# Tokens sorted by expert group: 13 routed units per pair of sequences in place of 24

### What is the reference?

```python
flat = layernorm(x.reshape(S, 128))
out_shared = swiglu(flat @ shared_in_w.T) @ shared_out_w.T + shared_out_b
g_idx = argmax(flat @ group_gate_w.T + group_bias, axis=-1)          # one of 2 groups
e_sel = (flat @ expert_gate_w.T)[the 4 experts of group g_idx] + expert_bias
topv, topi = top_k(softmax(e_sel), 2)
topv = topv / (topv.sum(-1) + 1e-8)
h_expert = swiglu(flat @ expert_in_w.T)                               # 256 wide, the same for all experts
routed = cnt @ expert_out_bias                                        # cnt: 1 for each chosen expert
for e in range(8):
    routed += comb[:, e:e+1] * (h_expert @ expert_out_weight[e].T)    # comb: 0 for experts not chosen
return x + out_shared + routed
```

### What was edited?

The gates now count, for each token of a pair, the tokens of the second group ahead of it (a masked reduction on VectorE and two matmuls), which gives each token a place: those of the first group from the front, those of the second from the back. GpSimd writes each tile's rows (normed token, gate values, number of its output row, residual) to these places of a buffer in HBM with an indirect transfer, 12 a pair; the sync engine reads them back in sorted order, the first part for the experts, the residual later. C begins with four steps that transpose the sorted tokens and scale them; routing and weights are worked out again from the sorted rows. An expert unit is now one of 12 tiles with the matrices of its one group, chosen by an offset that TensorE reads into a register; the one tile in which the groups meet gets a thirteenth unit for the second group (at place 2), whose operands ScalarE copies from an offset read into a register. Results are added in a buffer, and GpSimd writes them to the output rows with 12 indirect transfers a pair in place of four direct stores. The last two tokens of each sequence have output rows past the bound, and are left out. Buffers are laid out anew: three pairs' kept tokens become two, and the hidden parts of C share rooms. C has 45 units and four first steps in place of 56, B has seven more steps, and the order string is new. The core of the diff:

```diff
-EXPERT_UNITS = 2 * NT * 2
+
+EXPERT_UNITS = 2 * NT + 1
+MIXED = 2
...
+GATES, PLACE, HELD = D, D + NG, D + NG + 2
+ROW = HELD + D
+TOKENS = 2 * SEQ
+OUT_ROWS = NSEQ * OUT_LEN
...
+        def sorted_tile(n):
+
+
+            u = n - HIDDEN_UNITS - SHARED_UNITS
+            return u if 0 <= u < MIXED else u - 1 if u > MIXED else None
...
-            def store(p):
...
+            def load_tokens(p):
+                if p == 0:
+
+                    sp.wait_ge(*after("n3_ready", 1, 4))
+                else:
+                    sp.wait_ge(*after("pe_fs", p, 0))
+                    sp.wait_ge(*after("route", p, 0))
+                sp.wait_ge(*after("scattered", p, 2 * NT * 16))
+                src = by_group[p].rearrange("(t p) n -> p t n", p=TOK)
+                for s in range(2):
+                    sp.dma_start(tokens[0:TOK, s * NT:(s + 1) * NT, :],
+                                 src[:, s * NT:(s + 1) * NT, 0:PLACE + 2]).then_inc(S["sorted_in"], 16)
+
+            def load_residuals(p):
+                sp.wait_ge(*after("scattered", p, 2 * NT * 16))
+                if p:
+                    sp.wait_ge(stored, p * STORES)
+                src = by_group[p].rearrange("(t p) n -> p t n", p=TOK)
+                for s in range(2):
+                    sp.dma_start(result[0:TOK, s * NT:(s + 1) * NT, :],
+                                 src[:, s * NT:(s + 1) * NT, PLACE:ROW]).then_inc(S["sorted_rows"], 16)
...
+                    if name[:2] == "go":
+                        i = int(name[2:])
+                        if i == 0:
+                            pool.wait_ge(*after("ids", p, 1))
+                            pool.wait_ge(*after("rank", p, 8))
+                        for t in (2 * i, 2 * i + 1):
+                            nc.gpsimd.indirect_dma_start(
+                                by_group[p], bass.IndirectOffsetOnAxis(
+                                    ap=places[0:TOK, t:t + 1].bitcast(mybir.dt.uint32), axis=0),
+                                rows_room[0:TOK, t, :], None).then_inc(S["scattered"], 16)
...
+                    t = sorted_tile(n)
+                    if t is not None and t % TPC == TPC - 1:
+                        c = t // TPC
+                        pool.wait_ge(*after("acc", p, 4 * (t + 2)))
+                        dst = result[0:TOK, c * TPC:(c + 1) * TPC, 2:D + 2]
+                        TT(dst, dst, acc2[0:TOK, c % 2 * TPC:(c % 2 + 1) * TPC, :], ALU.add).then_inc(S["chunk_done"], 1)
+                        pool.wait_ge(*after("chunk_done", p, c + 1))
+                        for i in range(c * TPC, (c + 1) * TPC):
+                            nc.gpsimd.indirect_dma_start(
+                                out_rows, bass.IndirectOffsetOnAxis(
+                                    ap=result[0:TOK, i, 0:1].bitcast(mybir.dt.uint32), axis=0),
+                                result[0:TOK, i, 2:D + 2], None, bounds_check=OUT_ROWS - 1,
+                                oob_is_err=False).then_inc(stored, 16)
...
+                pe.wait_ge(*after("rank", p, 3))
+                mm(PS[0:TOK, 4, 0:2 * NT + 1], w("ones", p=TOK), seconds[0:TOK, :], start=True, stop=False)
+                mm(PS[0:TOK, 4, 0:2 * NT], w("tri", p=TOK), in_second[0:TOK, :], start=False,
+                   stop=True).then_inc(S["pe_rank"], 1)
...
+                def back(c):
+
+                    if c == 0:
+                        if p == 0:
+
+                            pe.wait_ge(*after("n3_ready", 1, 4))
+                        else:
+                            pe.wait_ge(*after("acc", p, 0))
+                        pe.wait_ge(*after("sorted_in", p, 32))
+                    if c >= 2:
+                        pe.wait_ge(*after("fs_ready", p, c - 1))
+                    for j in range(TPC):
+                        last = nc.tensor.transpose(PS[:, 6 + c % 2, tile(j)], tokens[0:TOK, c * TPC + j, 0:D],
+                                                   w("ident", 0, TOK, TOK))
+                    last.then_inc(S["pe_fs"], 1)
...
                 def expert(n):
-                    s, i, half = expert_unit(n)
-                    if i == 0 and half == 0:
-                        pe.wait_ge(*after("low_ready", p, (s + 1) * 2 * len(PARTS)))
-                    before = n - HIDDEN_UNITS - SHARED_UNITS
-                    if before >= 2:
-                        pe.wait_ge(*after("acc", p, EG * (before - 1)))
-                    elif half:
+                    t = sorted_tile(n)
+                    u = n - HIDDEN_UNITS - SHARED_UNITS
+                    if u == 0:
+                        pe.wait_ge(*after("low_ready", p, 4 * len(PARTS)))
+                        pe.wait_ge(*after("offsets", p, 1))
+                    if u == MIXED:
+                        pe.wait_ge(*after("mixed_ready", p, 4))
+                        group = BANK
+                    else:
+                        group = pe.value_load(offsets[p % 2][0:1, t:t + 1], min_val=0, max_val=BANK)
+                    if u >= 2:
+                        pe.wait_ge(*after("acc", p, EG * (u - 1)))
+                    elif u:
                         pe.wait_ge(*after("shared_added", p, 4))
-                    dst = PS[0:TOK, 6 + half, :]
+                    dst = PS[0:TOK, 6 + u % 2, :]
                     for hh in range(2):
-                        col = hh * EXP * D + half * BANK
-                        hi, lo = h_hi[s][hh][:, tile(i)], h_lo[s][hh][:, tile(i)]
-                        mm(dst, hi, part("expert_out", 0, col, col + BANK), start=hh == 0, stop=False)
-                        mm(dst, hi, part("expert_out", 1, col, col + BANK), start=False, stop=False)
-                        last = mm(dst, lo, part("expert_out", 0, col, col + BANK), start=False, stop=hh == 1)
+                        col = SPLIT["expert_out"][0] + hh * EXP * D
+                        if u == MIXED:
+                            hi, lo = (mixed[:, tile(2 * hh + i)] for i in range(2))
+                        else:
+                            hi, lo = h_hi_room[hh][:, tile(t)], h_lo_room[hh][:, tile(t)]
+                        high, low = (t[:, bass.ds(group + col, BANK)] for t in (w_hi, w_lo))
+                        mm(dst, hi, high, start=hh == 0, stop=False)
+                        mm(dst, hi, low, start=False, stop=False)
+                        last = mm(dst, lo, high, start=False, stop=hh == 1)
                     last.then_inc(S["pe_exp"], 1)
...
+                        at_col = act.value_load(offsets[p % 2][0:1, 2 * NT:2 * NT + 1], min_val=0,
+                                                max_val=(2 * NT - 1) * TOK)
+                        for i, t in enumerate((h_hi_room[0], h_lo_room[0], h_hi_room[1], h_lo_room[1])):
+                            A(mixed[:, tile(i)], t[:, bass.ds(at_col, TOK)], ACT.Identity).then_inc(S["mixed_ready"], 1)
...
+                rank_step(1, V.tensor_tensor(in_second[0:TOK, :], rows_room[0:TOK, :, GATES + 1],
+                                             rows_room[0:TOK, :, GATES], ALU.is_gt))
+                rank_step(2, V.tensor_tensor(counted[0:TOK, :, :], earlier_tiles[0:TOK, :, :],
+                                             in_second[0:TOK, :].unsqueeze(1).broadcast_to([TOK, 2 * NT + 1, 2 * NT]),
+                                             ALU.mult))
+                V.tensor_reduce(seconds[0:TOK, :], counted[0:TOK, :, :], AX.X, ALU.add).then_inc(S["rank"], 1)
...
+                V.tensor_tensor(place_first[0:TOK, :], index[0:TOK, :], counts, ALU.subtract).then_inc(S["rank"], 1)
+                rank_step(5, V.tensor_scalar(end[0:TOK, :], PS[0:TOK, 4, 2 * NT:2 * NT + 1], -1.0, TOKENS - 1.0,
+                                             ALU.mult, ALU.add))
+                rank_step(6, V.scalar_tensor_tensor(place_diff[0:TOK, :], counts, end[0:TOK, 0:1], place_first[0:TOK, :],
+                                                    ALU.add, ALU.subtract))
+                rank_step(7, V.tensor_tensor(place_diff[0:TOK, :], place_diff[0:TOK, :], in_second[0:TOK, :], ALU.mult))
+                V.tensor_tensor(places[0:TOK, :], place_first[0:TOK, :], place_diff[0:TOK, :],
+                                ALU.add).then_inc(S["rank"], 1)
...
+                    if n == 5:
+                        alone = second_tile[p % 2][0:TOK, 0:2 * NT].unsqueeze(2).broadcast_to([TOK, 2 * NT, EG])
+                        dve.wait_ge(*after("rank", p, 10))
+                        dve.wait_ge(*after("route", p, 19))
+                        V.tensor_tensor(share_part[0:TOK], comb[0:TOK, :, 1, :], alone, ALU.mult).then_inc(S["shares"], 1)
+                        dve.wait_ge(*after("shares", p, 1))
+                        V.tensor_tensor(share[0:TOK], share_part[0:TOK], comb[0:TOK, :, 0, :],
+                                        ALU.add).then_inc(S["shares"], 1)
...
+                    if u == MIXED:
+                        at_col = dve.value_load(offsets[p % 2][0:1, 2 * NT + 1:2 * NT + 2], min_val=0,
```

(100 more changed lines are left out.)

237 lines of the change are left out of this document (156 added, 81 removed).

### What does the profiler show before the change?

One profiled execution on the slowest core, in us unless ns is written; L12 is line 12 of the kernel. 1 busy time (PEld: TensorE's weight loads), 2 busy tenths in 40 slices (PEclk: granted clock), 3 DMA queues, 4 the chain that ended last, 5 costly groups with the idle time before them and its releaser, 6 DMA issues.

```text
span 646.3 us, 10488 instructions
## 1 busy us (share of the span) xinstructions
PE 580.5 (90%) x3728; PEld 414.6 (64%) x3728; DVE 481.3 (74%) x1616; ACT 253.4 (39%) x632; POOL 200.1 (31%) x274
## 2 busy tenths in 40 slices
PE   5758779985999999899999999898999989989994
PEld 2436465554666688667667678676567867778772
DVE  0597885659898579998986588998865397874573
ACT  1638861074525454453425443554123420235000
POOL 1541263105525040444225211445141132233000
PEclk9987869997899999999999999999799989979998
DMA  7100000000010000000000000000000000000000
GB/s 278 48 2 1 2 0 2 2 2 1 0 49 2 1 3 1 1 25 1 25 2 2 1 1 2 13 12 7 19 1 1 1 2 10 16 24 1 1 24 24
DMA packets 8152, 9.75 MB, mean 15 GB/s; under 512 B 307, under 2 KB 6309, under 8 KB 8101
## 3 DMA queue, kind: packets, MB, share of 16 engines
q1 hardware_dynamic: 8100, 9.09, 4.5%
HBM read 6.03 MB, written 3.06 MB: 14 GB/s over the span
## 4 chain that ended last, share of the span: by engine, by line
PE 65%; DVE 20%; ACT 7%; issue 3%; POOL 3%; DMA 1%; POOLq 0%; SPq 0%; ACTq 0%; DVEq 0%
PE PS L712 8%; PE PS L869 5%; PE PS L742 5%; PE PS L737 5%; PE PS L871 5%; PE PS L870 5%; PE PS L824 4%; PE PS L847 3%; PE PS L825 3%; PE PS L826 3%; PE PS L536 2%; PE PS L561 2%; PE PS L749 2%; DVE kept L1427 2%; DVE kept L1286 2%
## 5 line engine op out<-in xcount | busy, mean ns | idle before, releaser
L869 PE MATMUL PS<-w_hi,h_hi 128*125 128x512 f32 x192 | 82.5, 430 | 9.4 <-DVE acc L1427 9.2
L1427 DVE SCALAR_TENSOR_TENSOR kept<-PS,comb,kept 125x128 f32<-125x128 f32 x192 | 65.9, 343 | 18.5 <-PE PS L871 18.4
L871 PE MATMUL PS<-w_hi,h_lo 128*125 128x512 f32 x192 | 76.5, 398 | 0.0
L870 PE MATMUL PS<-w_lo,h_hi 128*125 128x512 f32 x192 | 76.2, 397 | 0.0
L1227 DVE TENSOR_TENSOR sm<-PS,weights 125x500 f32<-125x500 f32 x96 | 60.5, 672 | 18.7 <-PE PS L712 17.4
L462 POOL TENSOR_TENSOR q_own<-q,weights 128x500 f32<-128x500 f32 x48 | 51.1, 1074 | 54.6 <-PE PS L712 54.5
L824 PE MATMUL PS<-f_hi,w_hi 128*128 128x250 f32 x192 | 63.4, 330 | 3.9 <-DVE h_shared L1399 2.6
L1050 ACT ACTIVATE sil<-PS 128x250 f32<-128x250 f32 x96 | 36.1, 380 | 64.4 <-PE PS L826 63.2
L869 PEld LDWEIGHTS PS<-w_hi,h_hi 128*125 128x125 f32 x192 | 36.0, 187 | 33.8 <-DVE acc L1427 24.9
L712 PE MATMUL PS<-q_own,k 64*125 64x500 f32 x192 | 55.4, 643 | 2.1 <-POOL q_own L462 2.1
L825 PE MATMUL PS<-f_lo,w_hi 128*128 128x250 f32 x192 | 55.9, 291 | 0.0
(11 more groups left out here) (208 smaller groups left out, 1248.1 us busy)
## 6 DMA issues: line engine op xcount, KB each, us to landing
out<-kept SPq DMA_DIRECT2D x8, 312.5 KB
x<-x_cm SPq DMA_DIRECT2D x6, 375.0 KB, 3.8
kept<-wsplit SPq DMA_DIRECT2D x4, 384.0 KB, 8.8
weights<-wpack SPq DMA_DIRECT2D x1, 884.0 KB, 7.6
sm<-x_cm SPq DMA_DIRECT2D x2, 375.0 KB, 5.8
out<-kept SPq DMA_DIRECT2D x8, 61.5 KB
weights<-wpack SPq DMA_DIRECT2D x1, 456.0 KB, 3.6
q_own<-wpack SPq DMA_DIRECT2D x2, 4.5 KB
```

What stands on the lines that cost most here:

```text
L869: mm(dst, hi, part("expert_out", 0, col, col + BANK), start=hh == 0, stop=False)
L870: mm(dst, hi, part("expert_out", 1, col, col + BANK), start=False, stop=False)
L871: last = mm(dst, lo, part("expert_out", 0, col, col + BANK), start=False, stop=hh == 1)
L1427: V.scalar_tensor_tensor(dst, src, share, dst, ALU.mult, ALU.add).then_inc(S["acc"], 1)
```

### How fast was the old version?

| what | value |
|---|---|
| time, median of 3 runs | 645.5 us (645.37 to 647.39) |
| the profiled execution: its own time, its span | 648.11 us, 646.3 us |
| mean granted TensorE clock | 0.945 |
| TensorE matmuls busy | 580.5 us (90%) |
| VectorE busy | 481.3 us (74%) |
| ScalarE busy | 253.4 us (39%) |
| GpSimd busy | 200.1 us (31%) |
| expert matmuls (lines 869, 870, 871), 192 each | 82.5, 76.2, 76.5 us |
| folds on VectorE (line 1427) | 65.9 and 49.2 us |

### What happened to the run time?

Slower: a run takes 8.4% more time than it did.

With the change the kernel took 699.94 us (median of 4 runs, 698.17 to 705.08) against 646.44 us for the kernel before on the same chips: 1.0838 times, 95% interval 1.0789 to 1.0886, or 53.5 us slower. The profiled execution has a span of 696.7 us, at a mean granted clock of 0.886 (0.945 before).

The account below looks back on a forecast made before the run. The prediction took TensorE to bound the kernel, 580.5 us busy in 646.3. Its sum was 645.5 - 63 (units left out) + 5 (TensorE additions) + 8 (register loads, VectorE steps) + 12 (scatter waits, final stores) = about 607 us, range 580 to 642.

Parts of the forecast that it names:

- The gain of 63 us from the units left out: Expert units: 44 fewer at 1.44 us of TensorE pitch each, 63 us, most of it on the path.
- 96 indirect transfers at 1.1 us, some 105 us of GpSimd, off the bound: GpSimd's scatters of sorted rows and results: about 105 us on an engine busy 200.1 us, so off the bound.
- scatter waits and the result transfers at the end: Waits for scatters and indirect stores at the kernel's end: 12 us added to the forecast time.
- The chain from gates to hidden units takes some 25 us, a reload about 4: From gates through rank, twelve scatters and reload to hidden units: some 25 us, with a reload landing in about 4 us.
- Covered by about as much work of pair 2: Last pair's sorting chain: covered by 6 shared and 13 expert units of pair 2, leaving some 5 us open.
- Added work of some 13 us in all (transposes, ranking, register reads): Added steps: 5 us of TensorE additions plus 8 us of exposed register loads and VectorE steps.
- Register reads as a danger: Expert units: each might stall TensorE for its register read, 48 reads of 1 us, as part of a slower outcome.
- The strongest way to slower, 655 us: Indirect transfers over 2 us, 48 register reads of 1 us and four waits of 12 us or more: near 655 us.

### Why was the prediction wrong?

It forecast 607 us (580 to 642) and a chance of 0.82 for faster; 699.9 us was measured, and the direction was wrong too. The main cause of the measured outcome: sorting puts a serial chain over all engines between a pair's gates and its experts, where the two had overlapped, with GpSimd's transfers in it and beside it, and the added steps cost 103 us, while the eleven units fewer a pair bring 50. In TensorE's record, against the kernel before with 13 units, the 103 us are 61 us more idle time (74.3 to 135.5) and 42 us more busy time (518.9 to 561.3): 13 us in added matmuls, and the rest in matmuls that last longer, at a mean granted clock of 0.886 in place of 0.940. Taking the change apart, one piece on top of the other:

```
kernel before                                               646.9
13 units in place of 24, nothing else                       596.8   -50
+ transposes, scaling and split behind the gates            624.7   +28
+ ranking, offsets, mixed unit, new layouts                 637.6   +13
+ new order of steps                                        644.2    +7
+ reload and buffer in HBM, by the sync engine              654.1   +10
+ 96 indirect transfers on GpSimd, the whole change         699.9   +46
```

Each step is the difference of two measured kernels; in another order of taking apart the pieces would differ somewhat. They ran on different chips, on which the kernel before took 645.9 to 648.3 us; by the ratios to it the steps are 27, 14, 5, 10 and 49 us, so the 7 and the 10 are known to a few us only. The 13 us weren't split further, so which of ranking, mixed unit and layouts holds them stays open; in the last pair the wait for VectorE's work on the mixed unit is 1.1 us. With a copy on the chip in place of the buffer the kernel took 645.2 us, so most of the 10 us are the buffer.

- **The gain of 63 us from the units left out.** Right in mechanism, somewhat large: with 13 units alone the kernel before falls by 50 us, 1.1 us a unit for a pitch of 1.44 us. In the last pair, where nothing else runs, the expert matmuls last from 564.8 to 583.8 us in place of 602.2 to 636.9, so those 16 us came as forecast.
- **96 indirect transfers at 1.1 us, some 105 us of GpSimd, off the bound.** The size was right: they take 1.2 us each, 116 us in all, and 1.49 us from one to the next. That they stay off the path because GpSimd has time left on average was the step that failed most. They come in runs of twelve, and other engines' small inputs stand behind them in GpSimd's one stream. With them replaced by direct stores the kernel is 46 us faster. The prediction allowed 12 us for scatter waits and the result transfers at the end. Replacing the result scatters alone saves 32 us: GpSimd needs 6.1 us for three tiles whose matmuls take 4.4, and ends 12 us behind TensorE. The Trainium skill, DMA: Bandwidth & Descriptors, section SWDGE vs HWDGE vs iDMA, says that descriptors of a transfer issued from GpSimd are computed in software by a GpSimd core; the trace is in line with it, with 1.19 us of GpSimd for each.
- **The chain from gates to hidden units takes some 25 us, a reload about 4.** Too short: it is 43 us in pair 0 and 52 to 60 in the others; the reload took 9.64 us, and twelve scatters with their landing 22 us. The 4 us were the page's 3.8 us for one load of x, 375 KB, which is 101 GB/s; the reload is two transfers of 410 KB (a KB is 1,024 bytes in these rows), 840,000 bytes, and while it ran the chip moved 96 GB/s (193 to 203 us, the residuals' transfer starting beside it). So the bytes were left out of the price. A direct store of all the rows, 1.6 million bytes, took 17.03 us at about the same rate. The 16 DMA engines were busy for only 0.31 to 0.33 of both stretches, while the first 16 us of the kernel before have 281 GB/s at a share of 0.75; why these transfers stay at a third was not tested. The Trainium skill, DMA: Bandwidth & Descriptors, section Anatomy of one DMA — SWDGE (gpsimd) path, fits the time of a transfer issued from GpSimd as 2.0 us plus the bytes at 436 GB/s; as an estimate by it one transfer of 840,000 bytes would take 3.9 us. The reload, issued by the sync engine, took 9.64 us, and the measurement decides.
- **Covered by about as much work of pair 2.** In the last pair six shared and thirteen expert units did stand there, but they ended at 608 us and the hidden units began at 625.2: the last two scatters of pair 3's rows ran after three of pair 2's results, so that the sorted tokens came at 617.7, and the low parts waited for the rest of these until 623.3, all in one GpSimd stream. The prediction did not look at the other pairs, though pair 0 has no earlier pair's experts to cover with: TensorE was busy 27.2 us of the 40 behind its rank, at a clock of 0.68.
- **Added work of some 13 us in all (transposes, ranking, register reads).** This term was too small by 28 us. With no transfer between ranking and experts the kernel stands 47 us above the kernel before with 13 units. With the old order of steps 41 are left, and the four first steps alone, put into the kernel before with 13 units, cost 28: what the attention stage had prepared beside the gates now follows them, part by part, over four engines. The prediction gave TensorE 5 us for all additions. The transposes of these first steps alone are busy 9.9 us, TensorE waits 9 us more, and its other matmuls last 12 us longer at the lower granted clock (0.917 for 0.940). The last two were in no term.
- **Register reads as a danger.** On TensorE they aren't one: two units start 2.98 us apart with them and 2.88 us without.
- **The strongest way to slower, 655 us.** It named four uncovered waits for sorted rows and GpSimd, which is what happened in the main, but thought of them as unlikely and as needing 2 us a transfer. At 1.49 us they were enough. Its sum is also wrong: 48 us of register reads and four waits of 12 us against a gain of 63 give about 679 us, and not 655.

### What carries over to other kernels?

A stage that reorders data makes everything behind it wait for everything ahead of it. Price it by the chain from the last input to the first output, over all engines and transfers, and compare that with what ran in this gap before, not with idle time elsewhere. Look also at TensorE's clock: here its matmuls lasted some 30 us longer at the lower mean granted clock, on top of 61 us more idle time. An engine with 69% of its time free is not free when its work comes in runs of twelve: look at what stands behind such a run in the same stream.

Before building such a change, run the old kernel with the work simply left out. Here that takes a few lines, and shows that 50 us are all that the sort may cost.

### What did the runs show of the hardware?

- An indirect transfer of 125 rows holds GpSimd 1.19 us for rows of 1,072 bytes and 1.20 us for rows of 512 bytes, with 0.30 us of issue before the next: between these two sizes its price does not go by the bytes. From issue to landing it took 3.8 and 3.2 us.
- A direct store of 1,500 rows of 1,072 bytes landed after 17.03 us, twelve scatters of as many rows about 21 us after the first's start. At this size scattering costs GpSimd's time, and 4 us more latency than the store.
- Six matmuls whose operand's place comes from a register took 1.49 us from start to start, against 1.44 us with a fixed place.
